# Earlier shift rows, routing of three batches inside the attention slots, and a shorter preparation

## What was changed

Three things are changed.

1. In short slots the piece M for the first half of the heads moves from place 28 to place 20, and the vector work that makes its input from place 20 to 17.
2. The routing is split. The input is added and batches 0 to 2 (12 of 16 token tiles) are normed and routed inside the last two slots; the logits of batches 0 and 1 stand at place 31 of the last but one slot, those of batch 2, the choice and the ranks in the last slot, which has a table of its own (`LAST`); 24 of the 32 scatters go out there. Batch 3 is routed in the experts block. The ranks come from a sum of matmuls over earlier tiles in place of a chain of vector additions. Token sums are kept in the output itself, so the final copy of sums to output is gone. The buffers `zrow` and `xin` share memory with the stacks of even jobs.
3. `prepare` loads and norms batch 0 only; the other three are normed in the vector queue of the layers block before its first slot. The constant rows of the stacks are loaded by 16 GpSimd DMAs after the norm weights have landed, where they were 16 memsets.

```diff
-    "M": [28, 0], "HV": [(1,), (2,)], "HT": [(5,), (6,)], "HQ": [(7,), (9,)], "HK": [(11,), (13, 14)],
-    "O": [(17, 18, 19, 19), (21, 25)], "SPLIT": (12, 14, 18, 20), "PARTS": 20, "RECIP": 5, "NORM": (13, 15),
+    "M": [20, 0], "HV": [(1,), (2,)], "HT": [(5,), (6,)], "HQ": [(7,), (9,)], "HK": [(11,), (13, 14)],
+    "O": [(17, 18, 19, 19), (21, 25)], "SPLIT": (12, 14, 18, 20), "PARTS": 17, "RECIP": 5, "NORM": (13, 15),
...
+LAST = {
+    "M": [0, 0], "HV": [], "HT": [], "HQ": [], "HK": [], "O": [(6,), (7,)], "LT": [(9,), (9,)],
+    "F1": [(10,), (11,), (12,), (13,), (14,), (15,), (16,), (17,)], "F2": [(18,), (19,), (20,), (21,)],
+    "SPLIT": (), "GELU": (14, 18), "PARTS": 0, "RECIP": 1, "NORM": (4, 4),
+    "LN_LT": dict(stats=[7, 7, 7, 7], aggregate=7, guess=7, newton=8, tiles=[8, 8, 8, 8]),
+}
...
+def route_pick(nc, link, each, r, q, t0, n):
+    pr, mx, inv, top, idx, idxf = (r[name] for name in ("pr", "mx", "lnv", "top", "idx", "idxf"))
+    link(nc.vector.tensor_reduce(mx[:, :], pr[:, :, :], AX, ALU.add))
+    link(nc.vector.reciprocal(inv[:, :], mx[:, :]))
+    link(nc.vector.tensor_tensor(pr[:, :, :], pr[:, :, :], inv[:, :, None].to_broadcast([P, n, NE]), ALU.mult))
+    each(lambda t: nc.vector.max(top[:, t, :], pr[:, t, :]), n)
+    each(lambda t: nc.vector.max_index(idx[:, t, :], top[:, t, :], pr[:, t, :]), n)
+    link(nc.vector.tensor_copy(idxf[:, :, :], idx[:, :, 0:2]))
+    for i in range(2):
+        link(nc.vector.tensor_tensor(r["pick"][:, i, :, :], q.lane[:, None, :].to_broadcast([P, n, NE]),
+                                     idxf[:, :, i:i + 1].to_broadcast([P, n, NE]), ALU.is_equal))
+    return nc.vector.tensor_tensor(q.pickb[:, t0:t0 + n, :], r["pick"][:, 0, :, :], r["pick"][:, 1, :, :], ALU.add)
...
+def route_ranks(nc, bank, q, r, t0, n):
+    flat = lambda lo, hi: q.pickb[:, lo:hi, :].rearrange("p t e -> p (t e)")
+    last = t0 + n - 1
+    mm = nc.tensor.matmul(bank[:, 0:n * NE], r["upper"][:, :], flat(t0, t0 + n), start=True, stop=False)
+    for by in range(1, last + 1):
+        lo = max(t0, by)
+        mm = nc.tensor.matmul(bank[:, (lo - t0) * NE:n * NE], r["ones"][:, :], flat(lo - by, last + 1 - by), start=False, stop=by == last)
+    return mm
...
+            load_x(0)
             sp.wait_ge(s_condz, 1)
             sp.dma_start(condT[:, :, 0:B], a["condT"].rearrange("(k p) b -> p k b", p=P)).then_inc(s_cond, 16)
             for i in range(4):
@@ -176,6 +326,8 @@
             sp.dma_start(nb[:, :, :], a["nb"]).then_inc(s_nb, 16)
             sp.dma_start(mask8[0:B, :], a["mask"]).then_inc(s_mask, 16)
             sp.dma_start(mask8[B:2 * B, :], a["mask2"]).then_inc(s_mask, 16)
+            for i in range(1, NT // TT):
+                load_x(i)
...
-            pairs_of = lambda ap: ap.rearrange("p h n -> p (h n)").bitcast(F32)
+            pool.wait_ge(s_nw, 64)
             for i in range(2):
                 for e in range(2):
                     heads = slice(8 * e, 8 * e + 8)
-                    first, second = first_rows(e) + 32, second_rows(e) + 32
-                    pool.memset(pairs_of(qs[i][first:first + 32, heads, :]), TWO_ONES).then_inc(s_rows, 1)
-                    pool.memset(pairs_of(qs[i][second:second + 32, heads, :]), 0.0).then_inc(s_rows, 1)
-                    pool.memset(pairs_of(ks[i][first:first + 32, heads, :]), 0.0).then_inc(s_rows, 1)
-                    pool.memset(pairs_of(ks[i][second:second + 32, heads, :]), TWO_ONES).then_inc(s_rows, 1)
-            pool.wait_ge(s_rows, 16)
+                    for stack, at, row in ((qs, first_rows(e), 0), (qs, second_rows(e), 1), (ks, first_rows(e), 1), (ks, second_rows(e), 0)):
+                        to = stack[i][at + BLOCK:at + HALF, heads, :].rearrange("p h n -> p (h n)").bitcast(F32)
+                        pool.dma_start(to, a["fixed"][row:row + 1, :].to_broadcast([HALF - BLOCK, H // 2 * S // 2])).then_inc(s_rows, 16)
...
+            logits = lambda b: [("ZT", 2 * b, 0, 1), ("ZT", 2 * b + 1, 0, 1), ("ZL", b, 0, 1)]
+            if k == JOBS:
+                plan[31] += logits(0) + logits(1)
+            if k == JOBS + 1:
+                plan[2] += logits(2)
+                plan[5].append(("ZR", 0, 0, 1))
...
+            def write_tokens():
+                for b in range(B - 1):
+                    tiles = slice(TT * b, TT * (b + 1))
+                    sp.wait_ge(q.s_sum, b + 1)
+                    if b == B - 2:
+                        wait_read(sp, JOBS, "F2", 3)
+                    sp.dma_start(out[0:T, :].rearrange("(t p) d -> p t d", p=P)[:, tiles, :], x[:, tiles, :]).then_inc(q.s_acc, 16)
...
+            def send_rows(lo, hi):
+                if lo == 0:
+                    pool.wait_ge(s_pad, PAD_DMAS * 16)
+                    pool.wait_ge(s_goal, 1)
+                for t in range(lo, hi):
+                    for i in range(2):
+                        send_row(pool, r, q, 0, t, i).then_inc(q.s_sent, 16)
...
+                if k == JOBS:
+                    routing_constants()
+                    wait_read(pool, k - 1, "F2", 3)
+                    add_inputs(0)
+                    add_inputs(1)
+                if k == JOBS + 1:
+                    send_rows(0, TT)
...
+                if k == JOBS + 1:
+                    send_rows(TT, EARLY)
...
+            def routing(k, at):
+                if k == JOBS and at == 24:
+                    dve.wait_ge(q.s_sum, 2)
+                    routing_stats(0, 2 * TT)
+                if k == JOBS and at == 28:
+                    dve.wait_ge(s_p2full, 64 * (JOBS - 1))
+                    routing_normed(0, 2 * TT, 1)
+                if k == JOBS + 1 and at == 0:
+                    wait_read(dve, JOBS, "F2", 3)
+                    routing_stats(2 * TT, EARLY)
+                if k == JOBS + 1 and at == 1:
+                    routing_normed(2 * TT, EARLY, 2)
+                if k == JOBS + 1 and at == 3:
+                    wait_read(dve, k, "ZL", B - 2)
+                    wait_read(dve, JOBS, "ZL", B - 3)
+                    route_shift(nc, link, r, EARLY).then_inc(s_rmax, 1)
+                if k == JOBS + 1 and at == 4:
+                    dve.wait_ge(s_rexp, 1)
+                    dve.wait_ge(s_rconst, NE)
+                    dve.wait_ge(s_rsmall, 48)
+                    route_pick(nc, link, each, r, q, 0, EARLY).then_inc(s_pick, 1)
...
+                for b in (1, 2):
+                    x_stats(b)
+                side_work(-1, "HQ", 0)
+                x_stats(3)
+                wait_step(steps[0])
+                for t in range(NT - TT):
+                    step(nc.vector.bn_aggr(xmv[:, t, :], xst[:, t, :]))
+                wait_step(steps[0])
+                nc.vector.tensor_scalar(xve, xmv[:, :, 1], EPS, None, ALU.add).then_inc(s_xvar, 1)
+                side_work(-1, "HQ", 1)
+                rotated(0)
+                side_work(-1, "HK", 0)
+                dve.wait_ge(s_xguess, 1)
+                dve.wait_ge(s_xvar, 1)
+                wait_step(step(nc.vector.scalar_tensor_tensor(xln, xy, -0.5, xy, ALU.mult, ALU.mult)))
+                wait_step(step(nc.vector.tensor_tensor(xln, xln, xve, ALU.mult)))
+                wait_step(step(nc.vector.scalar_tensor_tensor(xy, xln, 1.5, xy, ALU.add, ALU.mult)))
+                residual(0)
+                side_work(-1, "HK", 1)
+                lowest(0)
+                rotated(1)
+                x_normed(1)
+                residual(1)
+                x_normed(2)
+                lowest(1)
+                x_normed(3)
...
-            sp.wait_ge(s_sent, 16 * 2 * NT)
+            sp.wait_ge(q.s_sent, 16 * 2 * NT)
...
-            for i in range(4):
-                part = slice(i * (T // 4), (i + 1) * (T // 4))
-                sp.dma_start(out[part, :].rearrange("(p t) d -> p (t d)", p=P), acc[part, :].rearrange("(p t) d -> p (t d)", p=P)).then_inc(s_out, 16)
-            sp.wait_ge(s_out, 16 * 4)
+            sp.wait_ge(q.s_acc, 16 * (NT // TT))
...
-            for t in range(NT):
+            for t in range(LATE):
                 for i in range(2):
-                    pool.indirect_dma_start(rows, bass.IndirectOffsetOnAxis(goalu[:, i, t:t + 1], 0), zrow[:, t, :], None).then_inc(s_sent, 16)
-            pool.wait_ge(s_acc, 16 * (NT // TT))
+                    send_row(pool, r, q, EARLY, t, i).then_inc(q.s_sent, 16)
```

More of the change, by code:

```diff
@@ L17 @@
 from contextlib import ExitStack
+from dataclasses import dataclass
 import numpy as np
@@ L108, in run_slots, with routing_buffers @@
         slot(k, p2=1 <= k <= JOBS, p1=k < JOBS, tail=k >= 2, head=k + 1 < JOBS)
+@dataclass
+class Routing:
+    zrow: object
+    xin: object
+    pickb: object
+    lane: object
+    token: object
+    rw: object
+    rb: object
+    rows: object
+    s_sum: object
+    s_acc: object
+    s_sent: object
+EARLY = 3 * TT
+def routing_buffers(alloc, n):
+    return {
+        "st": alloc("rst", [P, n, 6]), "mv": alloc("rmv", [P, n, 2]), "lnv": alloc("rlnv", [P, n]),
```

(124 more changed lines are left out.)

330 lines of the change are left out of this document (167 added, 163 removed).

## The program it belongs to

```python
def block(x, cond, ctx):                       # six times, other weights each time
    x = x + attn(rope(adaln(x) @ Wq), rope(adaln(x) @ Wk), adaln(x) @ Wv) @ Wo
    x = x + attn(rope(adaln(x) @ Cq), rope(ctx @ Ck), ctx @ Cv) @ Co
    return x + gelu(adaln(x) @ F1 + f1b) @ F2 + f2b
y = x + block6(...block1(layernorm(x), cond, ctx))
z = layernorm(y)                               # 2048 tokens
probs = softmax(z @ router_w + router_b)
topk_p, topk_i = top_k(probs, 2); topk_p /= clip(sum(topk_p), 1e-9)
order = argsort(topk_i.reshape(-1))            # stable: by expert, then by token
rank = position inside the expert; keep = rank < 640
buf[expert, rank] = z[token]                   # for the kept ones
eo = gelu(buf @ w1 + b1) @ w2 + b2
out = y + scatter_add(token, eo[expert, rank] * topk_p)
```

## Where the time went without the edit

| | before |
|---|---|
| median of 3 runs | 4157.54 us |
| profiled execution, its time | 4151.1 us |
| its span | 4149.3 us |
| PE busy | 3757.3 us (91%) |
| DVE busy | 2806.9 us (68%) |
| ACT busy | 2487.8 us (60%) |
| POOL busy | 1110.6 us (27%) |
| 0 to 50 us: PE busy, DMA share | 10.78 us, 0.35 |
| 3800 to 3850 us: PE busy | 22.93 us |
| 3900 to 3950 us: PE busy | 17.67 us |
| 3950 to 4000 us: PE busy, POOL busy | 17.76 us, 19.39 us |
| 4000 to 4050 us: PE busy | 50.00 us |

### One profiled run, no edit

One profiled execution on the slowest core, in us unless ns is written; L12 is line 12 of the kernel. 1 busy time (PEld: TensorE's weight loads), 2 busy tenths in 40 slices (PEclk: granted clock), 3 DMA queues, 4 the chain that ended last, 5 costly groups with the idle time before them and its releaser, 6 DMA issues. The chain is left out here.

```text
span 4149.3 us, 52946 instructions
## 1 busy us (share of the span) xinstructions
PE 3757.3 (91%) x19478; PEld 1692.4 (41%) x19478; DVE 2806.9 (68%) x4476; ACT 2487.8 (60%) x4206; POOL 1110.6 (27%) x992
## 2 busy tenths in 40 slices
PE   3899999999999999999999999999999999986468
PEld 1233345433354433454433444433444433443346
DVE  6788866688766687766688767688666777652311
ACT  1477666677666676666676666677666666654112
POOL 3232322232222233222233222233222223210044
PEclk8899999999999999999999999999999999998779
DMA  5555534355443365433365433455433455411245
GB/s 143 129 140 133 126 78 93 75 144 143 111 91 78 83 153 140 106 89 78 86 152 139 111 77 83 92 144 140 111 81 87 102 145 144 112 47 44 78 104 115
DMA packets 281874, 448.72 MB, mean 108 GB/s; under 512 B 50632, under 2 KB 190032, under 8 KB 281296
## 3 DMA queue, kind: packets, MB, share of 16 engines
q1 hardware_dynamic: 237456, 380.61, 37.7%
q0 software_dynamic: 44160, 64.73, 6.6%
HBM read 278.54 MB, written 172.24 MB: 109 GB/s over the span
## 5 line engine op out<-in xcount | busy, mean ns | idle before, releaser
L890 ACT ACTIVATE prob<-ps 128x512 f32<-128x512 f32 x3072 | 1749.8, 595 | 1147.2 <-PE ps L815 1140.0
L1046 DVE TENSOR_REDUCE negmax<-ps 128x2 f32<-128x1024 f32 x1536 | 1814.3, 1218 | 288.3 <-PE ps L842 280.4
L815 PE MATMUL ps<-qstack,kstack 114*128 114x512 bf16 x3072 | 1128.6, 389 | 107.6 <-issue 58.5
L828 PE MATMUL psv<-prob,v 128*32 128x512 f32 x6144 | 830.5, 613 | 0.7 <-ACT prob L890 0.7
L815 PEld LDWEIGHTS ps<-qstack,kstack 114*128 114x128 bf16 x3072 | 283.8, 96 | 1231.1 <-ACT prob L890 725.8
L842 PE MATMUL ps<-kstack,qstack 49*128 49x512 bf16 x3072 | 483.7, 386 | 57.5 <-DVE negmax L1046 40.0
L790 PE MATMUL side<-nT,wf 128*128 128x256 f32 x1536 | 374.5, 387 | 9.9 <-DVE hT L1082 8.4
L658 POOL DMA_DIRECT2D qstack<-mrow x192 | 107.4, 561 | 958.1 <-ACT mrow L951 957.5
L646 POOL TENSOR_TENSOR low<-rot,parts 128x1024 bf16<-128x1024 f32 x94 | 200.1, 2129 | 590.9 <-ACT parts L923 590.9
L801 PE MATMUL side<-wf,hT 128*128 128x256 f32 x1536 | 348.0, 379 | 2.8 <-DVE x L1089 1.6
L1082 DVE TENSOR_SCALAR hT<-side,f1b 128x256 f32<-128x256 f32 x384 | 167.6, 478 | 269.0 <-PE side L790 268.5
(11 more groups left out here) (169 smaller groups left out, 3543.4 us busy)
## 6 DMA issues: line engine op xcount, KB each, us to landing
bounce<-parts SPq DMA_DIRECT2D x288, 256.0 KB, 2.5
qstack<-bounce SPq DMA_DIRECT2D x384, 192.0 KB, 5.6
kstack<-bounce SPq DMA_DIRECT2D x384, 192.0 KB, 6.3
value_sums<-osum SPq DMA_DIRECT2D x192, 256.0 KB, 6.7
bounce<-low SPq DMA_DIRECT2D x96, 256.0 KB, 2.1
hT<-value_sums POOLq DMA_DIRECT2D x96, 256.0 KB, 4.9
nT<-inverse POOLq DMA_DIRECT2D x96, 256.0 KB, 3.8
ctxT<-in_ctxT SPq DMA_DIRECT2D x24, 512.0 KB, 6.1
```

The source lines that it names most:

```text
L815: nc.tensor.matmul(ps2[:, n % RING2, :], kk[0:ROWS, h, kt * P:(kt + 1) * P], q[0:ROWS, h, :], start=True, stop=True).then_inc(s_p2full, 1)
L828: mm = nc.tensor.matmul(psv[32 * i:32 * i + 32, 0, :], v[j % 2][:, kt, (HD + 1) * h:(HD + 1) * h + 32], prob[:, 4 * (u % 2) + i, :], start ...
L890: nc.scalar.activation(prob[:, 4 * (u % 2) + i, :], ps2[:, n % RING2, :], ACT.Exp, scale=HD ** -0.5).then_inc(s_prob, 1)
L1046: nc.vector.tensor_reduce(out_at, ps1[:, 2 * (n % 2):2 * (n % 2) + 2, :], AX, ALU.max, negate=True).then_inc(s_p1free, 1)
```

## Expected

PE was taken as the bound, 3757.3 of 4149.3 us busy, with the change acting where PE waits. Gains of 44 (routing, net), 35 (shift-row wait), 9 (preparation) and 9 (final copy) sum to 97 us: 4060 us, range 4022 to 4095.

## On the chip

The kernel now needs 3.5% less time.

The changed kernel takes 4013.94 us (median of 4 runs, 4010.91 to 4017.16), and the kernel before, run beside it again, 4154.48 us (4142.25 to 4168.53). The ratio is 0.9652 with a 95% interval of 0.9634 to 0.9670, so 3.5% faster. The forecast was 4060 us with a range of 4022 to 4095: right in direction, too small in size.

What follows compares the result with a forecast made beforehand.

Steps and rivals of the forecast that it cites:

- The step that failed: First pass-2 matmul of short slots: waits of 58.5 us over 25 places, read as the shift-row copy; 35 us gained.
- The routing: From input load after the layers to first expert transpose: about 98 us cut to 37, 61 us gained.
- The price ahead of it: Last two slots: logits delay last value matmuls about 12 us, choice and ranks delay last output projection some 5 us.
- The preparation: Before the layers block: start at about 25 us, not 35.64, and 2 us more inside it; 9 us gained.
- The final copy: At the kernel's end: the copy beginning at 4140.31 of 4149.3 us goes; 9 us gained.
- The strongest way to a slower kernel: In-order routing pieces delay last two slots over 61 us, waits pass to stack loads: near 4175 us; slower by over 1%: 0.02.

Runs made afterwards that it cites:

- three other traces: Kernel before with M at 20 and its vector work at 17 (4063.88 us), with M at 27 (4138.38 us), with M at 30 (4174.23 us).

## Afterwards

### Why the prediction was right in direction and too low in gain

The main cause of the outcome is that the shift rows of the short slots are now copied before the next job's stack loads are issued. The layers run in slots, one attention job after the other; a short slot is one without a feed-forward. The stack loads are SyncE's loads of the next job's queries and keys, 192 KB each. The shift rows are the negated maxima of the scores, which a GpSimd DMA of 16 KB writes into the query stack, and the first score matmul of the next slot's exponentials waits for them. The change issues this copy from place 20 of the slot's 32, where it was 28, with the vector work that feeds it at 17, where it was 20. With these two table entries alone the kernel before went from 4146.07 to 4063.88 us, and with them alone undone the changed kernel went from 4013.94 to 4113.78 us: 82 to 100 of the 140 us. Two things went with them. The matmul no longer waits at the start of 25 slots, which is 56.7 us in the profile. And TensorE's granted clock no longer falls to 0.5 behind those pauses, which is 29.5 us more.

Point by point, from the two profiled executions (slots 1 to 47 run from the first exponential of the first attention job to that of the last, slot 48 is the last job's):

- **The step that failed** is the size of one term. The prediction read 58.5 us of waits for the copy, held that "the stack loads land almost as late", and so took 35 us. Slots 1 to 47 gained 81.9 us, and 86.0 by the two table entries alone. That the wait was the copy's was right. The bound set beside it was not: in every kernel the last 4 KB packet of the stack loads starts, by the median, 0.6 to 1.6 us ahead of the slot's last exponential, and with the copy out of the way the pauses are 0.1 us in sum, so all of the wait was to be had. Beyond that the sum of waits was taken for the whole price, with nothing for the clock, although 29.5 us were lost in 17 slots, 1.7 us each. The forecast also left out slot 0, the one before them, whose end waited 6.36 us for the same copy and which gained 11.5 us in all (8.8 by the two table entries alone).
- **The routing** behind the layers, which the prediction cut from 98 us to 37, was right: 99.9 us from the end of the layers to the first expert transpose became 34.4, a gain of 65.4 for a forecast of 61. Its terms hold too: 8.9 us for the scatters (10 forecast), 3.6 for the logits (3), 6.7 for landing and loading rows (6.5).
- **The price ahead of it**: the delay of the last value matmuls by the logits was forecast at 12 us. They started 0.65 us after the last exponential before and 12.7 us after it now: 12.1. Choice and ranks ahead of the last output projection were forecast at 5 and cost 7.1, but that this is near is luck, for most of it is another term. From the last value matmuls to the chain's last vector product it is 20.1 us and was 15.1, so 5.0 of the 7.1 us went into the chain's own loads (that of the denominators took 3.4 us to land before and 6.1 us now, with three output writes of 512 KB beside it). Only some 2 us lie behind that product, where the vector work on the ranks stands.
- **Missed on the other side**: slot 48 grew by 12.0 us, as the four input loads were issued just ahead of the small loads of an attention chain. With these loads moved behind the first write of value sums, the slot took 81.2 us in place of 91.7, and the kernel 4003.89 us. And the stretch from the last output projection to the end of the layers grew by 8.4 us, from 57.8 to 66.2. Not all of that is the change's, as the same stretch with the old tail took 61.4 to 61.7 us in three other traces. A gap of PE of 5.06 us ahead of 3794.94 us and matmuls at the lower clock lie in it. The matmuls ahead of the gap end at 3789.9 us by the record, but VectorE, which waits for them, starts only at 3794.01 us. GpSimd issues row scatters until 3791.4 us, and with the input loads moved VectorE waits 4.77 us at the same place; the cause stays open.
- **The preparation**, forecast at 9 us, gave 8.5, in another way: the layers block begins 4.8 us earlier and not 10, and 3.7 us are won inside that block, where I expected a loss of 2. That the sum fits is luck, and the three other traces with the old preparation have the first score matmul at 81.5 to 82.9 us, not 80.7, so a gain of this size is known to some 2 us only.
- **The final copy** of the token sums to the output, forecast at 9 us, gave 6.8: from the start of the last scatter's issue to the end it was 12.8 us and is 6.0, as the landing of the scatters and the end of the program remain. The whole stretch from the first expert transpose on gained 6.3.

The misses outside of slots 1 to 47 nearly cancel, which is luck: 62 us were forecast for them all and 52 came (133.9 less 81.9), in the profiled pair, with slot 0's 11.5 us against the 20.4 us that slot 48 and the end of the layers lost. What is left is the 47 us of slots 1 to 47. The strongest way to a slower kernel, that the routing's pieces hold up the last two slots by more than the routing frees, acted in part: these slots lost 39.6 us (12.0, 19.2 and 8.4) against 65.4 us freed, and at least 10.5 of the 39.6 came from the place of the input loads.

### What to carry to other kernels

A small GpSimd DMA issued among SyncE's large loads came nearly as late as those loads, in the short slots and in slot 48: move its issue ahead of the burst, or the burst behind it, and not a place or two. Inside the burst 1.4 us of an earlier issue shortened a pause by 0.5 us only. When a wait of TensorE is taken away, count the wait in full, unless a row shows what else ends at that moment, and add the stretch at lower clock that follows it (here half as much again).

### What the runs showed of the hardware

- A 16 KB copy from GpSimd took 2.0 us from issue to landing once SyncE's stack loads were through and 5.7 us among them. A 32 KB load took 2.1 us or 6.7 us, by whether 2 MB of input loads were issued just ahead of it.
- TensorE was granted 0.5 of its clock right behind a stretch in which it was busy 0.90 of 4.20 us; a slot of some 60 or 90 us that held such a drop was about 1.7 us longer in the mean, and 15 of 25 pauses of 0.4 to 4.5 us were followed by one. The Trainium skill, TensorE: Matmul & The Clock Gate, section "What's actually happening", says that activity releases a throttle which is the default; the rows agree, and pauses in the midst of a dense stretch brought it back here.
- VectorE and TensorE were done with the preparation at 17.7 us and GpSimd had issued its last DMA by 19.7 us, but the next block began at 30.80 us, with packets of that queue moving until 29.1 us. That the block's end waits for those DMAs is read from this order and wasn't tried by a kernel of its own; if so, the 16 DMAs in place of 16 memsets took back up to 11 us of what the shorter norm had won (an estimate from 30.80 less 19.7 us).
